# Scores of both query tiles one group ahead in the attention loop of a fused FFN-attention-FFN kernel

## What was changed

TensorE's order within a group changes: the scores of (G+1, tile 1) stand first and those of (G+1, tile 0) stand in the middle, ahead of the turn of tile 1. Before, the scores of (G+1, tile 0) stood first, and behind the turn of (G+1, tile 1) came the scores of (G+2, tile 1), a group further on. The scores of (1, tile 1) that stood ahead of the loop go. On VectorE the row blocks stay in the same order, and `invert(G-2)` moves by one row block: before it stood behind rows(G+1, 0), now it stands between rows(G+1, 1) and rows(G+1, 0).

```diff
-    ORDER = [(SCORE, 0), (EXP, 3), (VALUE, 0, 0), (VALUE, 1, 0), (EXP, 2), (VALUE, 2, 0), (VALUE, 3, 0), (TURN, 1),
-             (SCORE, 1), (EXP, 1), (VALUE, 0, 1), (VALUE, 1, 1), (EXP, 0), (VALUE, 2, 1), (VALUE, 3, 1), (TURN, 0)]
-    AHEAD = {0: 1, 1: 2}
+    ORDER = [(SCORE, 1), (EXP, 3), (VALUE, 0, 0), (VALUE, 1, 0), (EXP, 2), (VALUE, 2, 0), (VALUE, 3, 0), (SCORE, 0),
+             (TURN, 1), (EXP, 1), (VALUE, 0, 1), (VALUE, 1, 1), (EXP, 0), (VALUE, 2, 1), (VALUE, 3, 1), (TURN, 0)]
@@ def vector(dve):
         qkv.q_lo(dve, N - 1)
-        rows(1, 1)
         for G in range(N):
-            if G + AHEAD[0] < N:
-                rows(G + AHEAD[0], 0)
+            if G < N - 1:
+                rows(G + 1, 1)
             if G >= 2:
                 invert(G - 2)
-            if G + AHEAD[1] < N:
-                rows(G + AHEAD[1], 1)
+            if G < N - 1:
+                rows(G + 1, 0)
         invert(N - 2)
         invert(N - 1)
@@ def tensor(pe):
         scores(pe, 0, 0)
         turn(0, 1)
         qkv.last_turn(pe)
-        scores(pe, 1, 1)
         turn(0, 0)
         qkv.turns_read(pe, N - 1)
         for G in range(N):
             for kind, *at in ORDER:
-                if kind == SCORE and G + AHEAD[at[0]] < N:
-                    scores(pe, G + AHEAD[at[0]], *at)
+                if kind == SCORE and G < N - 1:
+                    scores(pe, G + 1, *at)
                 if kind == TURN and G < N - 1:
                     turn(G + 1, *at)
```

## The computation

```python
x = x + 0.5 * ffn(layernorm(x))      # NF4 weights dequantized, LoRA, relu
x = x + attention(layernorm(x))
x = x + 0.5 * ffn(layernorm(x))

# attention: 32 heads, 8 key/value heads, head size 32, 512 tokens
scores = einsum('bhqd,bhkd->bhqk', q, k) / sqrt(32)
chunk_max = causal_masked(scores).reshape(b, 32, s, 32, 16).max(-1)
_, topk_idx = top_k(chunk_max, 8)    # 8 chunks of 16 keys per query
allowed = causal & (chosen_chunk | first_128_keys | last_128_keys)
out = softmax(where(allowed, scores, NEG)) @ v
return out @ wo.T
```

## Where the time went without the edit

| | |
|---|---|
| median of 3 runs | 621.76 us (621.63 to 635.65) |
| the profiled execution | 618.86 us |
| its span, slowest core | 617.1 us (all cores 612.8 to 617.1) |
| TensorE busy | 569.7 us, 92% |
| VectorE busy | 484.7 us, 79% |
| ScalarE busy | 422.9 us, 69% |
| GpSimd busy | 73.1 us, 12% |
| chain that ended last, shares | PE 55%, DVE 21%, ACT 16%, DMA 4%, issue 3% |
| of it, line 1730 (maximum of each chunk, in `rows`) | DVE, 5% |

### Its profile

One profiled execution on the slowest core, in us unless ns is written; L12 is line 12 of the kernel. 1 busy time (PEld: TensorE's weight loads), 2 busy tenths in 40 slices (PEclk: granted clock), 3 DMA queues, 4 the chain that ended last, 5 costly groups with the idle time before them and its releaser, 6 DMA issues.

```text
span 617.1 us, 8522 instructions; the slowest of 8 cores (612.8 to 617.1 us)
## 1 busy us (share of the span) xinstructions
PE 569.7 (92%) x3247; PEld 452.4 (73%) x3247; DVE 484.7 (79%) x841; ACT 422.9 (69%) x429; POOL 73.1 (12%) x83
## 2 busy tenths in 40 slices
PE   0769799999999999999999869999899999999997
PEld 0647677777778888887788645555477999997886
DVE  5995999999996899988867799999655755555442
ACT  6999999999994999993647666666641444443330
POOL 0000000000000000000123225666730000000000
PEclk9997899999999999999999977999999999999999
DMA  8965545445438565446555224121181555545641
GB/s 239 328 142 177 222 171 194 181 172 188 187 147 301 196 213 194 169 173 219 164 147 149 44 44 162 39 68 35 36 211 59 190 175 167 161 157 183 188 136 69
DMA packets 32503, 98.66 MB, mean 160 GB/s; under 512 B 4471, under 2 KB 7004, under 8 KB 32012
## 3 DMA queue, kind: packets, MB, share of 16 engines
q1 hardware_dynamic: 31278, 97.56, 48.4%
q0 software_dynamic: 1184, 0.56, 0.5%
HBM read 69.93 MB, written 26.60 MB: 156 GB/s over the span
## 4 chain that ended last, share of the span: by engine, by line
PE 55%; DVE 21%; ACT 16%; DMA 4%; issue 3%; POOL 0%; SPq 0%; DVEq 0%; ACTq 0%; POOLq 0%
PE f_ps L1056 16%; ACT f_wf L770 13%; PE f_ps L1424 10%; PE f_ps L1478 10%; PE f_ps L503 5%; DVE at_cm L1730 5%; PE at_psc L1881 4%; PE f_ps L1103 3%; DMA f_wf<-codes 3%; DMA weights<-f_wf 1%; DVE at_left L1741 1%; DVE at_raw L1757 1%; DVE at_added L1739 1%; DVE at_m L1736 1%; DVE f_wf L898 1%
## 5 line engine op out<-in xcount | busy, mean ns | idle before, releaser
L770 ACT ACTIVATE f_wf<-f_wf 128x2048 f32<-128x2048 f32 (+1 forms) x144 | 244.9, 1763 | 13.3 <-DVE f_wf L898 12.2
L1056 PE MATMUL f_ps<-f_xt,f_hilo 128*128 128x512 f32 x528 | 127.8, 399 | 0.7 <-ACT f_xt L775 0.7
L1103 PE MATMUL f_ps<-f_hilo,f_ht 128*128 128x512 f32 x528 | 121.3, 390 | 0.4 <-DVE f_hilo L930 0.4
L1056 PEld LDWEIGHTS f_ps<-f_xt,f_hilo 128*128 128x128 f32 x528 | 101.8, 193 | 25.6 <-ACT f_xt L775 1.1
L1103 PEld LDWEIGHTS f_ps<-f_hilo,f_ht 128*128 128x128 f32 x528 | 98.9, 188 | 21.8 <-DVE f_hilo L930 0.8
L1276 DVE TENSOR_TENSOR f_hilo<-f_wf,f_hilo 128x1024 fp32r<-128x1024 f32 x44 | 53.9, 1225 | 39.5 <-ACT f_hilo L1375 39.5
L1375 ACT ACTIVATE f_hilo<-f_wf 128x1024 fp32r<-128x1024 f32 x44 | 46.4, 1055 | 31.5 <-PE f_ps L1478 31.5
L1424 PE MATMUL f_ps<-f_xt,f_hilo 128*128 128x256 f32 x528 | 66.9, 282 | 0.3 <-ACT f_xt L1360 0.3
L1424 PEld LDWEIGHTS f_ps<-f_xt,f_hilo 128*128 128x128 f32 x528 | 64.7, 188 | 0.7 <-issue 0.5
L1478 PE MATMUL f_ps<-f_hilo,f_ht 128*128 128x512 f32 x264 | 62.2, 395 | 0.0
L1478 PEld LDWEIGHTS f_ps<-f_hilo,f_ht 128*128 128x128 f32 x264 | 49.2, 188 | 11.8
(11 more groups left out here) (173 smaller groups left out, 735.6 us busy)
## 6 DMA issues: line engine op xcount, KB each, us to landing
f_wf<-codes SPq DMA_DIRECT2D x44, 512.0 KB, 4.5
weights<-f_wf SPq DMA_DIRECT2D x44, 512.0 KB, 2.9
f_wf<-weights SPq DMA_DIRECT2D x44, 512.0 KB, 3.6
qkv_wnat<-w_qkv SPq DMA_DIRECT2D x12, 512.0 KB, 4.3
at_wnat<-w_o SPq DMA_DIRECT2D x8, 512.0 KB, 3.6
f_upb<-up_b_split SPq DMA_DIRECT2D x12, 176.0 KB, 9.5
f_under_h<-x SPq DMA_DIRECT2D x4, 512.0 KB, 9.0
f_under_x<-x SPq DMA_DIRECT2D x1, 2048.0 KB, 11.2
```

What stands on the lines that cost most here:

```text
L770: act.activation(chunk(i), chunk(i), ACT.Prelu, scale=scale, bias=bias, alpha=alpha).then_inc(s_chain, 1)
L1056: pe.matmul(ps[:, UP_BANKS[j % UB], 0:tokens], w[wi][:, k, :], xt[:, xi, k, :], start=(k == 0 and wi == 0 and xi == 0), stop=False)
L1103: ins = pe.matmul(ps[:, OUT_BANKS[h][t], :], ht[:, hi, j, t * P:(t + 1) * P], w[wi][:, jj, :], start=(j == 0 and hi == 0 and wi == 0), sto ...
```

## A guess before measuring

The prediction took VectorE to bound the attention loop at 11.0 us a group and added 7.8 + 0.3 + 1.66 - 1.1 = 8.7 us to 621.76 us, giving 630.5 us, range 626.5 to 634.5.

## Measured

Change in run time: +0.64%.

The changed kernel takes 1.0064 times as long as the kernel before, with a 95% interval of 1.0046 to 1.0083. On the 621.32 us median of the kernel before, timed beside it, that is 4.0 us more, or about 625.3 us. I had forecast 8.7 us more and a range of 626.5 to 634.5 us, so the direction was right, and the forecast loss was more than twice the measured one.

The account below looks back on a forecast made before the run.

Parts of the forecast that it names:

- the direction: Whole kernel: slower by 8.7 us on 621.76 us, 1.4%; chance 0.86 within 2%, 0.13 slower by over 2%.
- a round trip: Attention loop, group 1 to group 7: VectorE waits over TensorE's turn and first scores, 1.3 us in six steps, 7.8 us.
- VectorE sets the pace: Attention loop: VectorE hardly idles, period 11.0 us a group; TensorE fits its work in and has scores ready before VectorE asks.
- nothing changes: After the last turn of the attention: what follows was taken as unchanged, so no time was added.
- fixed work: VectorE in the attention loop: two blocks of row work and one reciprocal per group, 11.0 us, 418.30 to 429.30.
- The first step: Group 0 to group 1: costs little, as VectorE has query work of the projection there, 0.3 us.
- The end: Last row block: one more reciprocal ahead of it, 1.66 us, less 1.1 us by which TensorE was late for the last turn.

## Afterwards

### Why the prediction was partly right: a wait found, a pace mistaken

One measure is used throughout: the stretch, which is the time from the first score product of the attention to the first output product, on core 2: 99.1 us before, 103.3 us in the changed kernel. Times of turns and maxima are of core 2 as well, and (3, tile 1) stands for group 3, tile 1.

**What was said of the direction, and why it held.** I said that TensorE's new order puts the scores of the next group behind a turn that waits for VectorE, and that VectorE then waits for a round trip. It does. From VectorE's last write for the turn to the next chunk maxima are 1.3 us in the changed kernel. VectorE still finishes its block in the first 0.2 us of that, so that it waits 1.1 us in five of the six steps from group 1 to group 7 and 1.3 in one, 6.8 us together, where I had summed 1.3 us for each, 7.8 us. Its waits for scores rose from 1.0 to about 11 us in all. The kernel became slower, by 0.64% where I had said 1.4%, and stayed within 2%.

**The step that failed: "VectorE sets the pace", 11.0 us a group, with each wait added on top.** VectorE hardly idled and stood on the chain that ended last, but it was working ahead. In the kernel before, core 2, the turns of tile 1 start 10.2 us apart, and the maxima and the last write that the first of them depends on long before:

```profile
406.65 1.16 DVE L1730 TENSOR_REDUCE at_cm<-at_psc 128x64 f32<-128x1024 f32 x1
...
411.79 0.22 DVE L1748 SCALAR_TENSOR_TENSOR at_added<-at_left,qkv_older 128x64 f32<-128x64 f32 x1
...
413.60 0.66 PE L1832 MATMUL at_pa<-qkv_ident,at_added 128*128 128x128 f32 x4
...
423.81 0.66 PE L1832 MATMUL at_pa<-qkv_ident,at_added 128*128 128x128 f32 x4
...
434.65 0.66 PE L1832 MATMUL at_pa<-qkv_ident,at_added 128*128 128x128 f32 x4
```

The maxima for the first of these started at 406.65, 7.0 us ahead; the row work needs 5.4 of them. One group earlier the distance was 8.3 us, one group later 6.2 (417.64 to 423.81), and at the last group 6.0 (428.65 to 434.65). TensorE went at its own 10.2 us, VectorE at 11.0, and the row blocks already done when TensorE began made up the difference over the few groups there are. From 395 to 437 us TensorE's turns waited 0.2 us for VectorE in all. Its scores waited for VectorE to have read `psc`, 1.5 us in four places, the longest two from 429 us on: there the lead was used up, and the last two turns of tile 1 stand 10.8 us apart (423.81 to 434.65). In the changed kernel the turns wait for VectorE five times from 390.3 to 440.9 us (waits of TensorE's weight loads: us in total, times, longest):

```profile
PEld at_pa L1830 <- DVE at_added L1747: 6.4, 5, 1.6
```

**The main cause of the measured outcome.** The changed TensorE order removes VectorE's lead: no scores of the next group can be made before the turn of the last one, and that turn needs VectorE's rows. The two engines then run in one loop, on the slowest core: rows of tile 1 4.50 us, reciprocal 1.66, rows of tile 0 up to the write 3.51, and turn, scores and hand-overs 1.33, together 11.0 us, in place of TensorE's own 10.2. On core 2, counted from the first score product, the turn of (3, tile 1) starts at 41.0 us before and 42.3 after, that of (7, tile 1) at 82.4 and 86.6, the last turn at 86.7 and 91.3, and the output product at 99.1 and 103.3. So 1.3 us come from the first groups, 2.9 from the four groups at 11.0 us in place of 10.2 (11.4 in the first of them after the change, and 10.8 in the last of them before it), and 0.4 from the last half group; behind the last turn 0.4 come back, where I had said that nothing changes. Up to the turn of (7, tile 1) the loss is thus 4.2 us, where the forecast had 7.8 and 0.3, 8.1 us together. That it is the loop was shown by cutting it: with the reciprocal in the changed kernel reduced from 256 columns to 16, about 1.5 us less, the period fell to 10.0 us and the stretch from 103.3 to 98.3 us, below the 99.1 of the kernel before. Of the 5.0 us, 4.1 came from the same four groups (40.3 us in place of 44.3) and 1.0 from the last half group. That the place of the reciprocal on VectorE is not the cause was shown too: with TensorE's new order alone, and VectorE's as before, the stretch was 103.5 us; with VectorE's new order alone it was 99.1 us, and the kernel took 0.9976 times as long as before.

**A term that was missed.** I took VectorE's 11.0 us as fixed work. About 1.2 us of it was a write of four columns held up behind GpSimd's subtraction; in the changed kernel the subtraction is over when the write comes, so VectorE's work fell to 9.7 us and the round trip brought it back to 11.0. This is why the sum of 11.0 and 1.3 was never seen. But in the kernel before it was nearly free: with the subtraction replaced by a clearing of about 1 us the writes took 4.1 us less, and the stretch went only from 99.1 to 98.3 us. With the same replacement in the changed kernel it stayed at 103.3 us.

**The first step was mis-sized, and this hardly mattered.** I gave the step from group 0 to group 1 0.3 us. VectorE waited 3.0 us there, because the turn ahead of the scores needs ScalarE to have placed the turn before, and ScalarE was busy with the queries of the projection (the turn started at 364.95 on core 2, when ScalarE's placing, begun at 364.21, was over). The turn itself is not later than before, 16.0 us behind the first score product in both kernels; it is the scores that now stand behind it. With those scores put back ahead of that turn, the wait went and the last turn came only 0.7 us earlier.

**The end.** One reciprocal more ahead of the last row block, 1.66 us, less TensorE's slack of 1.1 us, was to cost 0.6 us. The last half group, from the turn of (7, tile 1) to the last turn, took 4.3 us before and 4.7 after: 0.4 us, close to it.

### What to carry to other kernels

An engine that never idles need not set the pace: compare when it finishes a piece with when the next engine takes it, over several rounds, and read whether that distance shrinks, holds or is nought. When a reordering shortens how far one engine works ahead of another, do not add the new wait to the old period; add up the new loop, hand-over by hand-over, and compare it with the slower engine's own pace. An instruction's duration inside such a loop is not fixed work either: a move of 1 us can free it from, or put it into, the shadow of another engine.

### What the runs showed of the hardware that I had not expected

A VectorE write of 128x4 took 0.17 us in the changed kernel and up to 1.38 us in the kernel before; on its slowest core the long ones ended within 0.04 us of the end of GpSimd's 2.4 us subtraction, as 398.55 plus 1.38 against 397.51 plus 2.39. It is not the subtraction alone that holds them up. In the kernel before with the weights' low part cleared the longest was 0.58 us, begun at 420.66 on core 2 while GpSimd masked exponentials from 420.58 for 0.64 us. In the changed kernel with the short reciprocal five of the sixteen lasted 0.44 to 0.62 us on core 2, as 434.93 plus 0.44 against a product on GpSimd from 434.60 for 0.73 us. The Trainium skill, page "SBUF — State Buffer", section "Who interferes with whom", counts `tensor_scalar` among the instructions that can take the port pair shared with GpSimd; the trace agrees that four columns are enough for the full wait, 1.36 us. In which mode the write ran, no run here shows.
